# A four-stage transformer kernel: ScalarE normalises W3 block by block, and the row maxima run seven steps ahead of the exponentials

### Which function is being tuned?

```python
scores = jnp.einsum('bqhd,bkhd->bhqk', q, k) / jnp.sqrt(jnp.float32(D))
probs = jax.nn.softmax(scores.astype(jnp.float32), axis=-1)
out = jnp.einsum('bhqk,bkhd->bqhd', probs, v).reshape(B, S, E)
...
def nf4_quant_dequant(w):                       # BLOCKSIZE = 64
    flat = w.reshape(-1, BLOCKSIZE)
    absmax = jnp.max(jnp.abs(flat), axis=1, keepdims=True)
    normalized = flat / jnp.where(absmax == 0, 1.0, absmax)
    bounds = (NF4_CODE[:-1] + NF4_CODE[1:]) * 0.5
    idx = jnp.searchsorted(bounds, normalized)
    return (NF4_CODE[idx] * absmax).reshape(shape)
...
h = jax.nn.silu(x @ dq1.T) * (x @ dq2.T)        # y = h @ dq3.T
```

### What does the change do?

The DVE operation that multiplied each half of W3 by the reciprocals of its block maxima is gone. ACT does it with 86 activations (`Copy` with the block's reciprocal as scale), seven or eight in each of the 12 slots ahead of group 0. `score_rows` and `row_max` run `LOOK = 7` steps ahead of `score_cols`, where it was eight. A group's maxima are thus complete in step `t = 0`; `split_max` stands behind that step, and `turn_max` and the ACT copy behind it move from `t = 1` to `t = 2`, while the first `score_cols` of that group stays at the next `t = 0`.

```diff
+LOOK = 7
...
+        W3_SLOTS = SLOT(0, 0)
...
-                elif part == 2:
+                else:
...
-                    own.step(V.reciprocal(AM3[:, 3, :], AM3[:, 2, :]))
-                else:
-                    half = slice(43 * (part - 3), 43 * (part - 3) + 43)
-                    own.wait()
-                    V.tensor_tensor(blocks[:, half], blocks[:, half],
-                                    AM3[:, 3, half].unsqueeze(2).broadcast_to([P, 43, BLK]), ALU.mult).then_inc(w3_v, 1)
+                    V.reciprocal(AM3[:, 3, :], AM3[:, 2, :]).then_inc(w3_rec, 1)
...
-                if 3 <= i < NT - 1:
+                if 3 <= i < NT - 2:
                     w3_prepare(i - 3)
...
             for n in range(-2, NG + 2):
-                if n == -1:
-                    w3_prepare(4)
                 for t in range(TS_):
                     for j in range(REP):
-                        if 0 <= n + 2 < NG:
-                            row_max(n + 2, t, j)
+                        ahead = TS_ * n + t + LOOK
+                        if 0 <= ahead < TS_ * NG:
+                            row_max(ahead // TS_, ahead % TS_, j)
...
-                if 0 <= n + 2 < NG:
-                    split_max(n + 2)
+                    if t == 0 and 0 <= n + 1 < NG:
+                        split_max(n + 1)
...
+            def normalise_w3(slot):
+
+                blocks = W3F.rearrange("p (n k) -> p n k", k=BLK)
+                nblk = 4 * HF // BLK
+                if slot == 0:
+                    act.wait_ge(w3_rec, 1)
+                for i in range(nblk * slot // W3_SLOTS, nblk * (slot + 1) // W3_SLOTS):
+                    ins = A.activation(blocks[:, i, :], blocks[:, i, :], ACT.Copy, scale=AM3[:, 3, i:i + 1])
+                if slot == W3_SLOTS - 1:
+                    ins.then_inc(w3_v, 1)
...
-                    act.wait_ge(w3_v, 2)
+                    act.wait_ge(w3_v, 1)
...
+                    if SLOT(n, t) < W3_SLOTS:
+                        normalise_w3(SLOT(n, t))
                     if 0 <= n < NG:
                         exps(TS_ * n + t, 0)
                     signs(early(SLOT(n, t)), early(SLOT(n, t) + 1))
-                    if t == 1 and 0 <= n + 1 < NG:
+                    if t == 2 and 0 <= n + 1 < NG:
                         act.wait_ge(mt_tr, n + 2)
...
-                        if 0 <= n + 2 < NG:
-                            score_rows(n + 2, t, j)
+                        ahead = TS_ * n + t + LOOK
+                        if 0 <= ahead < TS_ * NG:
+                            score_rows(ahead // TS_, ahead % TS_, j)
                         if j < 2 and 0 <= n < NG:
                             score_cols(n, t, j)
-                        if j == 1 and t == 1 and 0 <= n + 1 < NG:
+                        if j == 1 and t == 2 and 0 <= n + 1 < NG:
                             turn_max(n + 1)
```

More of the change, by code:

```diff
@@ L364, in build @@
         bias_done = sem("bias_done")
+        w3_rec = sem("w3_rec")
         dve_step, act_step, pool_step = sem("dve_step"), sem("act_step"), sem("pool_step")
```

### Where does the old version spend its time?

One profiled execution on the slowest core, in us unless ns is written; L12 is line 12 of the kernel. 1 busy time (PEld: TensorE's weight loads), 2 busy tenths in 40 slices (PEclk: granted clock), 3 DMA queues, 4 the chain that ended last, 5 costly groups with the idle time before them and its releaser, 6 DMA issues. The chain is left out here.

```text
span 1312.6 us, 12034 instructions
## 1 busy us (share of the span) xinstructions
PE 1127.6 (86%) x3664; PEld 477.4 (36%) x3664; DVE 1112.3 (85%) x1274; ACT 797.1 (61%) x997; POOL 587.3 (45%) x464
## 2 busy tenths in 40 slices
PE   6869888888668789998889887889888989998998
PEld 3523333332234334443334332333333333334443
DVE  6787888888899999999867799999999999997311
ACT  1048888888698878897412567656665566543100
POOL 1686666661000000000000178999998899892000
PEclk9959999999879899998899979999999999999999
DMA  7000000000000100020000600100071012011000
GB/s 279 1 1 1 2 2 2 1 2 2 17 17 16 33 16 13 0 77 3 1 18 0 255 11 9 42 9 16 25 248 40 8 43 78 8 33 45 8 24 32
DMA packets 30991, 47.24 MB, mean 36 GB/s; under 512 B 8368, under 2 KB 16816, under 8 KB 30672
## 3 DMA queue, kind: packets, MB, share of 16 engines
q1 hardware_dynamic: 30928, 46.47, 10.5%
HBM read 44.10 MB, written 2.23 MB: 35 GB/s over the span
## 5 line engine op out<-in xcount | busy, mean ns | idle before, releaser
L1128 POOL TENSOR_TENSOR arena<-arena 128x1024 f32<-128x1024 f32 x128 | 300.1, 2357 | 45.9 <-DVE arena L890 44.3
L890 DVE TENSOR_TENSOR_SCAN arena<-psum,arena 128x1024 f32<-128x1024 f32 x128 | 290.2, 2277 | 3.1 <-POOL arena L1115 3.1
L1686 PE MATMUL psum<-arena 128*128 128x512 f32 x512 | 255.8, 614 | 27.0 <-POOL arena L1128 26.3
L1365 ACT ACTIVATE psum<-arena 128x512 f32<-128x512 f32 (+1 forms) x256 | 166.1, 682 | 143.4 <-DVE arena L890 142.3
L1222 ACT ACTIVATE arena<-arena 128x1024 f32<-128x1024 f32 (+2 forms) x210 | 223.1, 1106 | 46.6 <-DVE arena L734 37.4
L734 DVE SCALAR_TENSOR_TENSOR arena<-arena 128x1024 f32<-128x1024 f32 (+2 forms) x182 | 207.0, 1190 | 0.0
L677 DVE TENSOR_REDUCE arena<-psum 128x1 f32<-128x512 f32 x256 | 169.8, 685 | 40.4 <-PE psum L1487 38.0
L1006 POOL TENSOR_TENSOR arena<-arena 128x4 f32<-128x4 f32 x8 | 8.7, 1084 | 387.4 <-DVE arena L542 387.4
L1604 PE MATMUL psum<-arena 128*128 128x512 f32 (+1 forms) x352 | 162.9, 623 | 12.3 <-ACT arena L1257 12.3
L1686 PEld LDWEIGHTS psum<-arena 128*128 128x128 f32 x512 | 94.7, 193 | 170.0 <-issue 103.4
L1167 ACT ACTIVATE arena<-psum 128x1024 f32<-128x1024 f32 x128 | 126.1, 1020 | 40.2 <-PE psum L1505 40.1
(11 more groups left out here) (154 smaller groups left out, 1472.2 us busy)
## 6 DMA issues: line engine op xcount, KB each, us to landing
arena<-rows SPq DMA_DIRECT2D x32, 512.0 KB, 6.9
arena<-w SPq DMA_DIRECT2D x20, 256.0 KB, 3.0
arena<-w_in SPq DMA_DIRECT2D x16, 256.0 KB, 2.7
arena<-w_out SPq DMA_DIRECT2D x4, 1024.0 KB, 5.4
arena<-w SPq DMA_DIRECT2D x1, 2752.0 KB, 17.5
arena<-x SPq DMA_DIRECT2D x2, 1024.0 KB, 8.6
arena<-arena SPq DMA_DIRECT2D x128, 1.0 KB, 1.7
arena<-w_in SPq DMA_DIRECT2D x1, 2048.0 KB, 7.9
```

Of the source, the lines that this page charges most:

```text
L890: V.tensor_tensor_scan(HF_[:, q % HN, :], bank(2 + 2 * (q % 2), 2), db.rearrange("p n t -> p (n t)"), 0.0, ALU.mult, ALU.add).then_inc(sca ...
L1128: G_.tensor_tensor(G[q % GN], HF_[:, q % HN, :], CR[:, 2 * p:2 * p + 2, :].rearrange("p n t -> p (n t)"), ALU.mult)\
L1365: A.activation(psum[:, at_ + h:at_ + S], D[k % 2][:, h:S], ACT.Exp, scale=AC[:, NS * (k % DC) + n:NS * (k % DC) + n + 1]).then_inc(da_done, 1)
L1686: mm = T.matmul(bank(YS), ident, G[q % GN][:, h * S:h * S + S], start=False, stop=(p == PER - 1 and h == 1))
```

### How fast was the old version?

| | before |
|---|---|
| time, median of 3 runs (lowest to highest) | 1320.82 us (1314.63 to 1324.15) |
| profiled execution, its own time | 1314.41 us |
| its span in the profile | 1312.6 us |
| busy share of the span: PE / DVE / ACT / POOL | 86% / 85% / 61% / 45% |
| busy us, 40 to 100 us: PE / DVE / ACT / POOL | 46.29 / 51.70 / 18.81 / 48.70 of 60 |
| busy us, 150 to 200 us: PE / DVE / ACT / POOL | 43.10 / 42.83 / 42.54 / 31.30 of 50 |
| granted clock of TensorE, 40 to 100 us / 150 to 200 us | 0.71 / 1.00 |

### Did it help?

The kernel now needs 2.5% more time.

The changed kernel takes 1353.2 us against 1320.82 us (medians of five executions each): the ratio is 1.0253, with a 95% interval of 1.0213 to 1.0293, that is 28 to 39 us slower. One of the five executions of the changed kernel, 1370.63 us, was a slow one and is not in the ratio. The profiled execution took 1359.93 us by its own time, its span in the profile is 1358.1 us.

What follows compares the result with a forecast made beforehand. The prediction took the attention loop to be bound by PE and DVE handing each other score rows through two banks, neither with much slack. Its terms, 4 + 3.7 + 15, about 22 us more, gave 1342 us, range 1321 to 1362.

Steps and rivals of the forecast that it cites:

- The transfer: Attention loop, maxima's copy to landing, 6.2 us: PE stalls 2 to 4 us per group, 1 us net for 15 groups, 15 us.
- One more step of 3.7 us: Attention loop: one more step runs with both kinds of scores, 3.7 us more, which the shorter tail does not repay.
- The start ahead of group 0: Ahead of group 0: maxima's copy waits behind about 79 ACT activations, first score_cols near 102 instead of 98, 4 us lost net.
- DVE's second half of W3, 4.06 us on the path: In the loop: DVE's multiplication of W3's second half took 4.06 us, all on the path, and the change removes it.
- The way to not slower: Attention loop: stall hides wholly in PE and DVE idle time, ACT keeps up, 1313 us; chances: within 1% 0.22, faster 0.10.

### Why was the prediction right on the side and short on the size?

The kernel was forecast at 1342 us, about 22 us slower (the sum of its terms is 22.7); it became 1353.2 us, some 33 us slower. The main cause is the one that the forecast gave the most to: the shorter lead leaves the transfer of the row maxima uncovered. With W3 normalised by VectorE (DVE) as before and only the lead of seven steps kept, the kernel took 1359.67 us, ratio 1.0306 to the kernel before; with both parts kept and a group's maxima issued as two DMA transfers instead of eight, it took 1319.75 us, ratio 1.0029. TensorE (PE) waited for the landing of a group's maxima 0.4 us in all before, 32.9 us in the changed kernel, and not at all with two transfers.

**The transfer: right mechanism, one row misread, term mis-sized.** The forecast took 6.2 us from the end of ACT's copy of the maxima to the landing, a stall of 2 to 4 us per group, and 1 us net after what idle time hides, 15 us in all. The row at 111.16 us that it read as the landing, with 0.66 us of PE already waiting for it, is the last pair of transposed score matmuls of the group before, which waited for an exponential that ended at 111.0 us. The transfer landed at the same 111.0 us, 6.1 us behind the copy, and the group that needed it started at 113.34 us without a wait. So the time of the transfer came out right by luck, while the claim that PE waited already was wrong: 2.3 us of margin were left there. In the changed kernel the time is 6.15 and 6.2 us, and the stalls are 1.2 to 3.5 us. The net is larger: from the first transposed scores to the last addition of attention, the changed kernel needs 277.4 us and the one with two transfers 247.4, so the term is 30 us, 1.9 us per group. The idle part of it was sized well: the loop has 19.2 us more idle time on PE, 1.2 us per group. Missed was that PE, with a wait in every group, also ran its matmuls at a lower granted clock, 0.93 instead of 0.99 over the loop, with 14.3 us more busy time for the same instructions. The two add up to 33.5 us for the loop between the first and the last transposed scores; 3.5 us of them are regained in the tail behind it.

**One more step of 3.7 us: missed.** The forecast added 3.7 us, as one more step of the loop computes both kinds of scores. With two transfers and seven steps of lead, 247.4 us pass from the first transposed scores to the last addition, and 247.2 us in the kernel before (247.3 with two transfers there too). The forecast reckoned that the shorter tail would not repay the additional step; it did, all but 0.2 us.

**The start ahead of group 0: right order, wrong size, and not in the time.** The forecast had the start of the first transposed scores 4 us later, as ACT's copy of the first group's maxima stands behind about 79 of the 86 new activations. The copy was put near 95 us and came at 97.86, the scores at 102 and came at 104.7 us, 7.1 us later than before. The 86 activations were taken as 0.2 us each, 17 us; they start 0.24 us apart, (3.44 - 0.33) / 13 from the first row of 14 in a line, so 20.6 us. And the chain was longer than the forecast had it: it runs from ACT to POOL, whose additions for the rounding wait for ACT's terms, and from the queries that POOL stacks for a later group to PE, which stood idle for 10.7 us. With the W3 work on ACT as the only change, attention ended 5.8 us later by the trace, but the kernel took 1316.88 us against 1316.84, ratio 0.9999 (0.9969 to 1.0029). In the profiled executions 1.9 us of it are left at the end. Why so little reaches the end is open.

**DVE's second half of W3, 4.06 us on the path: right in the main.** The forecast counted all of it as gained. Leaving it out of the kernel before took 3.2 us from the stretch between the first score rows and the first transposed scores, and gave 1313.24 against 1318.91 us, ratio 0.9961 (0.9935 to 0.9987). In the changed kernel this gain is spent at once, as PE waits for POOL at the place where it used to wait for DVE.

**The way to not slower: open for two fifths of the stall.** It needed the stall to hide wholly in idle time that PE and DVE have anyway. About two fifths did: PE's idle time ahead of the row scores fell from 19.5 to 5.7 us, while its waits for the landing rose by 32.5 us.

### What carries over to other kernels?

A lead in a software pipeline covers the slowest thing between producer and consumer, and that may be a handful of tiny transfers issued one by one: before shortening a lead, take the time from the last producer to the landing from the trace and compare it with the steps that are left. Count the calls to make sure that the row that seems to wait for the transfer is the one that needs it. Where it no longer fits, make the transfer shorter (here two issues instead of eight) ahead of giving up the lead. And price a recurring stall of TensorE with the granted clock after it, not by the stall alone.

### What did the runs show of the hardware?

- **Eight transfers of 1 KB take 6.2 us, though one lands in 1.7 us.** In the changed kernel PE, which waited for the last of eight, started 6.15 and 6.2 us after the copy's end; an estimate from the two numbers is (6.2 - 1.7) / 7 = 0.64 us per further issue from the one queue, and in the timeline the eight issues of one group start at 153.12 to 157.47 us, 0.62 us apart. With two transfers of 4 KB, the same bytes, PE's waits for the landing fell from 32.9 us to none. The Trainium skill, "DMA: Bandwidth & Descriptors", section "Rules for kernel authors", says to coalesce many small transfers into a large one, as below 64 KB one pays mostly overhead; the trace agrees, as the waits went with the number of transfers at the same bytes.
- **The clock fell in a loop with regular waits of 1 to 4 us.** The kernel before was granted 1.00 (the 2.4 GHz level) from 110 us to the end of the loop. The changed kernel was granted 0.93 in the mean of the loop, with stretches of 0.80 to 0.89 between 230 and 270 us, where waits of 3.54, 2.48 and 2.13 us end at 229, 248 and 268 us. It did not fall behind every such wait: 1.00 stands from 140 to 180 us and from 300 to 320 us, with waits of 2.15 us at 159 and 2.14 us at 303 us. The kernel with two transfers and the same lead was granted 1.00 from 150 us to the end of the loop.
- **DVE and POOL block each other.** Beside DVE's multiplication of two SBUF operands, three POOL copies took 3.38 us instead of 0.59, and a POOL subtraction beside the first half 4.16 us instead of 0.88. The DVE operation itself took 3.01 us in the first half and 4.06 in the second, which started at 80.14 us beside a POOL addition that ended at 81.32. The Trainium skill, "SBUF — State Buffer", section "Who interferes with whom", states that a DVE instruction with two SBUF inputs contends with a GpSimd instruction that reads SBUF. It calls the contention for the shared pair of ports an exclusive lock. The trace agrees: the first of the three copies ended about with DVE's operation (84.3 and 84.2 us), and that operation was about 1.1 us longer where POOL's addition was under way.
- **A small activation is nearly all fixed cost.** 64 elements took 332 ns. The Trainium skill, "ScalarE: Activation LUTs", section "What ACT_TABLE_LOAD costs", gives 186 ns + 0.833 ns per element, 93 ns more for a pointer operand (here the scale), and an overlap of 93 ns; an estimate worked out from it is 332 ns each and 239 ns apart, and the trace shows 332 and 239.
